# Global attention layer: first sequence loaded and normalised by halves, queries and keys projected by three passes of split operands

## The edit

The first sequence is loaded in two halves ahead of everything else, its statistics, inverse roots and normalisation go by halves, and the rest of the engines no longer wait for the band mask, which POOL builds after the inverse roots of the first two sequences. The loads of the local layer's weights go behind those of all sequences. For queries and keys, the transposed input is now held as a high part in PE's faster float32r format (one more copy by ACT for each half sequence) and the remainder (one subtraction by DVE for each half, at tiles 1 and 2), the weights likewise once, and each projection is three float32r passes instead of one float32 matmul. The values still use the float32 input.

```diff
...
@@ -216,6 +216,9 @@
                 return t + t // TPB + 1
             return bounded(t + (t >> 3) + 1, 1, BATCH * (TPB + 1) - 1)
+        xT_hi, xT_lo = w_qkv_hi[:, 0:SEQ], w_qkv_lo[:, 0:SEQ]
+        w_in_hi, w_in_lo = w_1_hi[:, 0:2 * DIM], w_1_lo[:, 0:2 * DIM]
+
         block = ctx.enter_context(nc.Block())
         x_t = x.rearrange("b (i p) c -> b p i c", p=P)
         out_t = out.rearrange("b (i p) c -> b p i c", p=P)
@@ -223,6 +226,8 @@
         @block.sync
         def _(sp):
+            sp.dma_start(xs[:, 0:GT, :], x_t[0][:, 0:GT, :]).then_inc(S["x_first"], DMA)
+            sp.dma_start(xs[:, GT:TPB, :], x_t[0][:, GT:TPB, :]).then_inc(S["x_ld"], DMA)
             sp.dma_start(w_in[:], W).then_inc(S["w_in_ld"], DMA)
             sp.dma_start(b_col[:], b[0:2 * DIM].rearrange("(s c) -> c s", s=2),
                          allow_slow_non_contiguous=True).then_inc(S["w_in_ld"], DMA)
@@ -256,13 +261,11 @@
                 assert len(loads) == WF_LOADS
                 load("wf_ld", loads)
-            for n in range(BATCH):
-                if n:
-                    sp.wait_ge(S["x_ld"], DMA * n)
+            for n in range(1, BATCH):
+                sp.wait_ge(S["x_ld"], DMA * n)
                 sp.dma_start(xs[:, n * TPB:(n + 1) * TPB, :], x_t[n]).then_inc(S["x_ld"], DMA)
-                if n == 0:
-                    load_attention_weights(0)
-
+
+            load_attention_weights(0)
             sp.dma_start(base[:, :, 0:2, :], xpos[:, :, 0:2, :]).then_inc(S["consts"], DMA)
             for s in (2, 3):
                 for h in (0, HALF):
@@ -356,21 +359,37 @@
         def _(pool):
             pool.memset(ident[:], 0.0).then_inc(S["iota0"], 1)
             pool.memset(causal[:], 0.0).then_inc(S["iota0"], 1)
-            pool.memset(band[:], 0.0).then_inc(S["iota0"], 1)
             pool.memset(half_neg[:], -0.5)
             pool.memset(neg_one[:], -1.0)
             pool.memset(sums[:], NORM_MIN2)
             pool.memset(mv3[:], 0.0)
             pool.memset(eps[:], LN_EPS).then_inc(S["zeroed"], 1)
-            pool.memset(ys[:, :, :].rearrange("p (n i) c -> p n i c", n=BATCH)[:, :, 0, :], 0.0).then_inc(S["zeroed"], 1)
-            pool.wait_ge(S["iota0"], 3)
+            pool.wait_ge(S["iota0"], 2)
             pool.affine_select(out=ident[:], in_=ident[:], compare_op=ALU.not_equal, fill=1.0, base=0,
                                pattern=[[-1, P]], channel_multiplier=1).then_inc(S["iota0"], 1)
             pool.affine_select(out=causal[:], in_=causal[:], compare_op=ALU.is_ge, fill=NEG, base=0,
                                pattern=[[-1, P]], channel_multiplier=1).then_inc(S["zeroed"], 1)
-            n = 4
+            def rsqrt(dst, src, wait, done, n):
+
+                pool.wait_ge(S[wait[0]], wait[1])
+                pool.tensor_tensor(dst, src, eps[:, 0:n], ALU.add).then_inc(S["pool_step"], 1)
+                pool.wait_ge(S["pool_step"], pstep(1))
+                pool.tensor_tensor(dst, dst, half_neg[:, 0:n], ALU.pow).then_inc(S[done], 1)
+
+            def pstep(k):
+                return pcount[0] + k
+            pcount = [0]
+            pool.wait_ge(S["zeroed"], 3)
+
+            for n, cols in enumerate((slice(0, GT), slice(GT, TPB), slice(0, TPB))):
+                pcount[0] = n
+                rsqrt(rstd[:, cols], mv[:, cols, 1], ("n_mv", n + 1), "n_rstd", cols.stop - cols.start)
+
+            pool.memset(band[:], 0.0).then_inc(S["iota0"], 1)
+            pool.memset(ys[:, :, :].rearrange("p (n i) c -> p n i c", n=BATCH)[:, :, 0, :], 0.0).then_inc(S["iota0"], 1)
+            n = 5
             for lo in (0, WINDOW):
                 for kind, own in ((0, 1), (1, 0), (2, 0)):
                     rows = band[lo:lo + WINDOW, kind, :].rearrange("p (h s c) -> p h s c", h=HEADS // 2, c=WINDOW)
@@ -386,30 +405,11 @@
                         pool.memset(rows[:, :, 1 - own, :], BAND_NEG).then_inc(S["iota0"], 1)
                     n += 1
             pool.wait_ge(S["iota0"], n)
-            pool.sem_inc(S["zeroed"], 1)
-
-            def rsqrt(dst, src, wait, done, n):
-
-                pool.wait_ge(S[wait[0]], wait[1])
-                pool.tensor_tensor(dst, src, eps[:, 0:n], ALU.add).then_inc(S["pool_step"], 1)
-                pool.wait_ge(S["pool_step"], pstep(1))
-                pool.tensor_tensor(dst, dst, half_neg[:, 0:n], ALU.pow).then_inc(S[done], 1)
-
-            POOL_A = 2 + 3 * SLOTS
-
-            def pstep(k):
-                return pcount[0] + k
-            pcount = [0]
-            pool.wait_ge(S["zeroed"], 5)
-
-
-            for n in range(2):
-                pcount[0] = n
-                rsqrt(rstd[:], mv[:, :, 1], ("n_mv", n + 1), "n_rstd", TPB)
+            pool.sem_inc(S["band_ok"], 1)
             def slot_norms(s, u, applied):
-                r, m, step = rstd3[:, u, :], nmean3[:, u, :], 2 + 3 * s
+                r, m, step = rstd3[:, u, :], nmean3[:, u, :], 3 + 3 * s
                 if applied is not None:
                     pool.wait_ge(S["a_oap"], applied)
                 pool.wait_ge(S["ln_mv"], s + 1)
@@ -517,7 +517,7 @@
         def _(act):
             A = act.activation
-            act.wait_ge(S["zeroed"], 5)
+            act.wait_ge(S["zeroed"], 3)
             A(warm[:], eps[:, 0:1], ACT.Exp)
             act.wait_ge(S["a_bcol"], 1)
@@ -526,6 +526,7 @@
                 act.wait_ge(S["ch_ps"], 8 * q + j + 1)
                 c = slice((j % 2) * BANK, (j % 2 + 1) * BANK)
                 if j < 2:
+                    A(xT_hi[:, c], bank(ps), ACT.Copy).then_inc(S["ch_hi"], 1)
                     done = A(xT[:, c], bank(ps), ACT.Copy)
                 elif j < 4:
                     done = A(qT[:, u, c], bank(ps), ACT.Identity, bias=b_col[:, 0:1], scale=ATT_SCALE)
@@ -736,13 +737,15 @@
                 return last
             dve.sem_inc(S["c_out_free"], 2)
-            dve.wait_ge(S["w_in_ld"], 3 * DMA)
-            V.tensor_scalar(b_col[:, 0:1], b_col[:, 0:1], ATT_SCALE, None, ALU.mult).then_inc(S["a_bcol"], 1)
-            dve.wait_ge(S["iota0"], 4)
-            V.tensor_copy(identb[:], ident[:]).then_inc(S["zeroed"], 1)
-            dve.wait_ge(S["zeroed"], 5)
             xt_ = lambda bt, i: xs[:, bass.ds(bt * TPB + i, 1), :].rearrange("p a c -> p (a c)")
             yt_ = lambda bt, i: ys[:, bass.ds(bt * (TPB + 1) + 1 + i, 1), :].rearrange("p a c -> p (a c)")
+
+            def x_low(q, h):
+
+                c = slice(h * BANK, (h + 1) * BANK)
+                dve.wait_ge(S["ch_hi"], 2 * q + h + 1)
+                dve.wait_ge(S["ch_a"], 6 * q + h + 1)
+                V.tensor_tensor(xT_lo[:, c], xT[:, c], xT_hi[:, c].bitcast(f32), ALU.subtract).then_inc(S["ch_lo"], 1)
             def v_out(q, u, j, ps):
@@ -751,21 +754,38 @@
                                 bank(ps).rearrange("p (i c) -> p i c", c=DIM),
                                 bv_all[:].unsqueeze(1).broadcast_to([P, 4, DIM]), ALU.add).then_inc(S["ch_v"], 1)
+            def first_stats(h):
+
+                dve.wait_ge(S["x_ld" if h else "x_first"], DMA)
+                stats(mv[:, h * GT:(h + 1) * GT], st[:, h * GT:(h + 1) * GT], lambda i: xs[:, h * GT + i, :], GT, h, "n_step").then_inc(S["n_mv"], 1)
+
             def sequence_stats(n):
                 dve.wait_ge(S["x_ld"], DMA * (n + 1))
-                stats(mv, st, lambda i: xs[:, n * TPB + i, :], TPB, n, "n_step").then_inc(S["n_mv"], 1)
-
-            def sequence_norm(n):
-                dve.wait_ge(S["n_rstd"], n + 1)
-                for i in range(TPB):
+                stats(mv, st, lambda i: xs[:, n * TPB + i, :], TPB, n + 1, "n_step").then_inc(S["n_mv"], 1)
+
+            def sequence_norm(n, tiles=range(TPB)):
+                dve.wait_ge(S["n_rstd"], n + 2 if n else tiles[0] // GT + 1)
+                for i in tiles:
                     if n and i in (0, 4):
                         dve.wait_ge(S["ch_ps"], 1 + i // 4)
                     V.tensor_scalar(xn[:, i, :], xs[:, n * TPB + i, :], mv[:, i, 0:1], rstd[:, i:i + 1],
                                     ALU.subtract, ALU.mult).then_inc(S["a_xn"], 1)
-            sequence_stats(0)
-            sequence_norm(0)
+            dve.wait_ge(S["iota0"], 3)
+            V.tensor_copy(identb[:], ident[:]).then_inc(S["zeroed"], 1)
+            dve.wait_ge(S["zeroed"], 3)
+            first_stats(0)
+            first_stats(1)
+            sequence_norm(0, range(0, GT))
+            sequence_norm(0, range(GT, TPB))
+            dve.wait_ge(S["w_in_ld"], 3 * DMA)
+            V.tensor_copy(w_in_hi, w_in[:, 0:2 * DIM]).then_inc(S["w_in_ok"], 1)
+            dve.wait_ge(S["w_in_ok"], 1)
+            V.tensor_tensor(w_in_lo, w_in[:, 0:2 * DIM], w_in_hi.bitcast(f32), ALU.subtract).then_inc(S["w_in_ok"], 1)
+            V.tensor_scalar(b_col[:, 0:1], b_col[:, 0:1], ATT_SCALE, None, ALU.mult).then_inc(S["a_bcol"], 1)
+            for h in range(2):
+                x_low(0, h)
             sequence_stats(1)
             def attention_weights_high(n):
```

(18 more changed lines are left out.)

## What the kernel has to compute

```python
def _L0_attn_ref(x, W, b):
    qkv = jnp.einsum('btc,cd->btd', x, W) + b
    q, k, v = jnp.split(qkv, 3, axis=-1)
    scale = 1.0 / math.sqrt(DK)                       # DK = 128, one head
    weights = jnp.einsum('btc,bTc->btT', q, k) * scale
    mask = jnp.tril(jnp.ones((T, T), dtype=jnp.float32))
    logits = jnp.where(mask == 0, jnp.float32(-9000000000000000.0), weights)
    attention = jax.nn.softmax(logits, axis=-1)
    return jnp.einsum('btT,bTc->btc', attention, v)

x = L0_attn_x                                         # (8, 1024, 128) float32
x = x + _layernorm(_L0_attn_ref(_layernorm(x), W, b))
x = x + _layernorm(_L0_ffn_ref(_layernorm(x), ...))
```

## Where the time went without the edit

| | |
|---|---|
| time, median of 3 | 1535.65 us (1535.3 to 1537.12) |
| profiled execution: time, span | 1537.7 us, 1535.9 us |
| busy in the span: PE, DVE, ACT, POOL | 94%, 87%, 80%, 67% |
| the chain that ended last: DVE, PE, issue, ACT | 40%, 37%, 14%, 7% |
| PE busy, 0 to 26 us (before the tiles of sequence 0) | 10.31 us |
| PE, DVE, ACT busy, 150 to 182 us (tiles of the global layer) | 31.76, 25.08, 21.95 of 32 us |

### One profiled run, no edit

How to read it: one execution, slowest core, us unless ns; L and a number is a source line. 1 busy time by engine, 2 the same in 40 slices (tenths; PEclk the granted TensorE clock), 3 DMA queues, 4 the chain that set the end, 5 groups by cost and what they waited for, 6 DMA issues and landing times.

```text
span 1535.9 us, 44429 instructions
## 1 busy us (share of the span) xinstructions
PE 1450.4 (94%) x15904; PEld 1185.6 (77%) x15904; DVE 1331.2 (87%) x3283; ACT 1223.6 (80%) x3857; POOL 1021.5 (67%) x1013
## 2 busy tenths in 40 slices
PE   5999996999999999999889979999999999998997
PEld 3777774778888888888778857888888888876886
DVE  4787777999999999999767779999999999995776
ACT  3667664889999999999744448999999999996886
POOL 4334345888888888888422167888888888882555
PEclk9999998999999999999999989999999999999999
DMA  5100000111221222221111202221221221211132
GB/s 163 27 1 1 1 5 6 41 44 45 45 46 45 46 46 59 45 45 43 36 35 36 56 20 58 45 45 45 45 45 45 58 46 45 45 42 32 45 74 69
DMA packets 125817, 66.09 MB, mean 43 GB/s; under 512 B 89460, under 2 KB 108832, under 8 KB 125600
## 3 DMA queue, kind: packets, MB, share of 16 engines
q1 hardware_dynamic: 125600, 63.24, 17.8%
HBM read 8.92 MB, written 4.19 MB: 9 GB/s over the span
## 4 chain that ended last, share of the span: by engine, by line
DVE 40%; PE 37%; issue 14%; ACT 7%; POOL 1%; ACTq 0%; POOLq 0%; DVEq 0%
DVE wnegmax L982 11%; DVE sums L956 10%; DVE region L966 10%; PE PS L1151 7%; ACT region L598 5%; PE PS L1219 5%; PE PS L1153 5%; PE PS L1152 4%; PE PS L1408 4%; PE PS L1189 4%; DVE region L977 4%; PE PS L1204 2%; PE PS L1172 2%; DVE hT_lo L948 2%; DVE ys L1000 2%
## 5 line engine op out<-in xcount | busy, mean ns | idle before, releaser
L456 POOL TENSOR_TENSOR rr<-ss,half_neg 128x16 f32<-128x16 f32 x128 | 372.6, 2911 | 142.5 <-DVE region L977 142.3
L615 ACT ACTIVATE region<-PS,wnegmax 128x128 f32<-128x128 f32 x1024 | 366.2, 392 | 1.1 <-DVE wnegmax L982 1.1
L434 POOL TENSOR_TENSOR region<-region 128x512 f32<-128x512 f32 x256 | 323.0, 1281 | 28.9 <-DVE region L966 28.8
L966 DVE TENSOR_TENSOR region<-PS,tab 128x1024 f32<-128x1024 f32 x256 | 312.3, 1220 | 26.2 <-ACT region L598 12.3
L615 ACT ACTIVATION_READ_ACCUMULATOR region<-PS,wnegmax 128x1 f32 x1024 | 238.0, 232 | 0.0
L1151 PE MATMUL PS<-w_qkv_hi,hT_hi 128*128 128x512 f32 x384 | 178.3, 464 | 28.4 <-DVE hT_lo L948 17.0
L598 ACT ACTIVATE region<-PS 128x512 f32<-128x512 f32 x256 | 153.9, 602 | 49.5 <-PE PS L1153 49.2
L993 DVE TENSOR_TENSOR region<-region,PS 128x512 f32<-128x512 f32 x256 | 176.0, 688 | 8.8
L982 DVE TENSOR_REDUCE wnegmax<-PS 128x4 f32<-128x512 f32 x256 | 174.4, 682 | 3.8 <-PE PS L1328 3.8
L1288 PE MATMUL PS<-ident,region 128*128 128x128 f32 x1024 | 154.4, 273 | 6.8 <-DVE region L993 5.0
L630 ACT ACTIVATE region<-PS 128x512 f32<-128x512 f32 x256 | 156.2, 611 | 5.2 <-PE PS L1288 5.2
(11 more groups left out here) (137 smaller groups left out, 3252.6 us busy)
## 6 DMA issues: line engine op xcount, KB each, us to landing
region<-region SPq DMA_DIRECT2D x254, 128.0 KB, 2.3
xs<-in_L_attn_x SPq DMA_DIRECT2D x8, 512.0 KB, 4.0
region<-ys SPq DMA_DIRECT2D x128, 32.0 KB, 1.7
region<-ys SPq DMA_DIRECT2D x32, 128.0 KB
out<-ys SPq DMA_DIRECT2D x16, 256.0 KB, 2.4
region<-ys SPq DMA_DIRECT2D x128, 28.0 KB, 1.8
region<-ys SPq DMA_DIRECT2D x32, 112.0 KB
region<-ys SPq DMA_DIRECT2D x128, 3.8 KB, 2.0
```

Source lines behind the costliest of these rows:

```text
L434: return pool.tensor_tensor(halves(rsum[:, s * INNER:(s + 1) * INNER]), halves(terms[:, s, 0, :]), halves(terms[:, s, 1, :])[:, :, ::-1, : ...
L456: pool.tensor_tensor(rr[:], ss[:, t % 2, :], half_neg[:], ALU.pow).then_inc(S["rr_ok"], 1)
L615: last = A(wprob[:, r, g, :], bank(3 + r, P, g * P), ACT.Exp, bias=wnegmax[:, h:h + 1], accum_out=wrowsum[:, u, 4 * r + g:4 * r + g + 1])
L966: V.tensor_tensor(terms[:, s].rearrange("p a (h d) -> p a h d", d=DH), bank(s).rearrange("p (h d) -> p h d", d=DH).unsqueeze(1).broadcast_ ...
```

## A guess before measuring

The prediction took PE's pace to bound the global layer's middle (31.76 of 32 us busy) and a chain of waits its opening. Terms 5.3 + 5 - 5, about 5.5 us saved, gave 1530.0 us, range 1525.0 to 1535.5.

## Timing with the edit

About level: a run takes 0.22% more time than it did.

The change is slower: 1539.41 us median (1536.84 to 1542.81, 7 runs) against 1536.76 us before (7 runs, the three of the table above among them), ratio 1.0022 with a 95% interval of 1.0012 to 1.0033. The traced execution of the change is the shortest of its seven (1536.84 us) and the traced one of before a long one (1537.7 us), so their spans, 1535.1 and 1535.9 us, don't show the difference; marks inside the two traces, times at which the same instruction starts, do.

A forecast was written before the change was run, and what follows sets the result against it.

The forecast's parts named there:

- an opening shorter by 5.3 us: Global layer's opening: earlier statistics and transposes bring the first row maximum from 26.81 to about 20 us; net 5.3 us saved.
- 5 us gained: Middle, seven sequences: three passes take about 0.85 us instead of 1.02 per projection, about 0.18 for each of 28.
- The loss in the middle: ACT's extra 0.60 us copy ahead of tiles 1 and 2's exponentials delays PE: 0.75 us per sequence, 5 us lost.
- DVE's subtractions fit where it waits for POOL: Middle sequences: DVE's two subtractions fit into its present waits for POOL; no cost was counted for them.
- 1.5 us given back later: After the opening: POOL builds the band just when the first tiles want their inverse roots, giving back about 1.5 us.
- The counter-case: Whole kernel: copies cost 8.4 us, subtractions delay row maxima by 3, opening gives only 4; time about 1538 us.

## Looking back

### Why the prediction was wrong

The forecast was 1530.0 us, faster by about 5.5: an opening shorter by 5.3 us, and in the middle 5 us gained by faster projections against 5 us lost to an extra copy. Measured were 1539.41 us against 1536.76.

- **Main cause.** Splitting the operands costs 9.3 us by the traces, more than the 7.9 us that the new loading gains. With the loading alone and float32 projections the kernel took 1530.56 us, 5.58 less than the kernel before; with the split added it took 1539.41, 2.65 more than the kernel before, so the split costs 8.2 us by the medians. By the traces, at the first row maximum of the last sequence, the change stands 9.3 us behind the kernel with the loading alone and 1.43 behind the kernel before: 3.4 us are lost in the opening (22.27 against 18.90 us, first row maximum), 1.4 in sequence 0 and 0.76 in each of six more.
- **The step that failed: "5 us gained" by the shorter projections.** The pass was sized well: the three take 0.70 us instead of 0.86, 0.16 less where the forecast had 0.18. But PE's 31.76 busy of 32 us was read as PE's setting the pace. After each projection comes the product of probabilities and values, whose weight loads wait for ACT's copy of the transposed probabilities; that wait, 0.65 us in the trace before, ends when the copy ends, however short the projection in front of it is. With one float32 matmul put back among the copies the kernel took 1539.39 us, the same, and 28.89 us for a sequence against 28.88. With copy and subtraction both taken out of the loop and the three passes left, a sequence took 28.11 us against 28.12 before. The term was 0, not 5. The trace of before had the sign of it, idle time on the weight-load queue, but the rows that the forecast rests on didn't hold it, and the busy share of PE's matmuls doesn't show it.
- **The loss in the middle, 0.75 us for each sequence, was right, and so was its mechanism.** It measured 0.76. It is ACT's high copy, ahead of the exponentials of tiles 1 and 2: PE's wait for them grew from 0.44 to 0.93 and from 0.33 to 0.62 us. Without DVE's subtraction the loss stayed at 0.76; with copy and subtraction both out it was gone.
- **That DVE's subtractions fit where it waits for POOL was right only beside the copy.** With the high copy out and the subtraction in, a sequence still lost 0.32 us, most of it since POOL's inverse root took 1.24 instead of 0.85 us next to a subtraction that began before it, and ACT waits for that root. From sequence 6 to 7 of that kernel the root began first and took 0.85 us, and the loss was 0.08.
- **The opening: 5.3 us forecast, 3.9 measured.** The forecast had the first row maximum at about 20 us and 1.5 us given back later. It came at 22.27 us: DVE's normalisation of the second sequence took 4.41 instead of 2.14 us while POOL wrote the band. The collision was foreseen at the wrong place: its price was put on the first tiles' inverse roots (1.5 us), not on DVE. With the two memsets moved ahead the normalisation took 2.68 us and the row maximum came at 20.51. The 3.03 us in which PE then stood idle were followed by a lower granted clock (0.57 over 24 to 28 us); sequence 0 lost 1.42 us instead of the 0.75 that it lost in the kernel with the two memsets moved ahead, where the granted clock was 1.00 there. So the opening was worth 4.54 - 0.67 = 3.9 us.
- **The counter-case came near by luck.** The forecast named about 1538 us as what would speak most strongly against it: full copies in each sequence (8.4 us), delayed row maxima (3 us), an opening of 4 us and still 5 us gained by the passes. The copies cost 5.3 us, the subtractions nothing beside them, and the passes gained nothing; only the opening was as said.
- **What stays open.** The terms by the traces sum to -3.9 + 7 x 0.76, about +1.4 us at the first row maximum of the last sequence; the medians say +2.65 (by the interval 1.8 to 5.1). In the local layers, whose arithmetic is unchanged, the two traces move by over 2 us against each other (from +1.4 to -0.9), for example where the granted clock over 890 to 925 us is 0.85 before and 0.95 after. The remaining 1.2 us were not traced to an instruction. In all seven changed kernels the difference from the kernel before is 0.1 to 2.3 us worse by the medians than at that row maximum (2.3 with the loading alone), so something after it may cost time in them all; no run separates it.

The two collisions, the normalisation beside the memsets and the inverse root beside the subtraction, agree with what the Trainium skill says ("SBUF — State Buffer", section "Who interferes with whom"): when a DVE instruction is in a mode that uses both port pairs, which a `tensor_scalar` within SBUF can enter, it and a GpSimd instruction contend, and whichever issues first fully blocks the other for its whole length; and a DVE instruction with two SBUF inputs contends with a GpSimd instruction that reads SBUF. Here the normalisation, which started 0.09 us behind the first memset, grew from 2.14 to 4.41 us, and the inverse root beside a two-input subtraction from 0.85 to 1.24 us.

### What to carry to other kernels

A busy PE is no proof that a shorter matmul pays: look at the instruction behind it, and at whose end its weight loads wait for; here that was another engine's copy that runs beside the matmul. Price a split of operands by its copies where they stand in the chain (two copies of 0.5 us of ACT's pace ahead of exponentials cost 0.76 us in a sequence; four projections shorter by 0.16 us could have repaid 0.64 at most), and time loading and arithmetic changes apart, since here the first alone is worth 0.4%. Work that is moved out of the way on POOL should be set against what DVE does at its new place.

### What the runs showed of the hardware

- In the change a DVE tensor_scalar that otherwise takes 0.34 us began at 16.74 us, beside two POOL memsets (1.38 and 0.95 us, from 16.65 to 18.91 us), and took 2.25 us; beside the small selects alone, with the memsets moved, the eight tensor_scalars took 2.68 us instead of 2.14.
- POOL's inverse root (a power of 128x3 numbers) took 1.24 to 1.37 us when a DVE subtraction of two SBUF operands (0.68 us) had begun 0.02 to 0.16 us before it, and 0.85 us when the root had begun first: ten cases of the one and, from sequence 6 to 7, two of the other, in the kernel without the high copy as in the change.
- In the middle of the global layer float32r passes of 128x512 follow each other every 0.23 us; a float32 matmul of that shape takes two passes of 0.43 us.
- In the opening the same passes take nearly twice as long, though the profile's granted clock reads 1.00 there: float32r passes start 0.43 us apart from 12.49 to 16.76 us in the change, and the eight float32 passes before took 6.64 us. So the granted clock of these first stretches doesn't tell the pace; the spacing of the passes does.
- In the change PE waited 3.03 us for the first exponential, and the granted clock of the stretch from 24 to 28 us, after PE had resumed, was 0.57: part of it ran at 1.2 GHz instead of 2.4. With one float32 matmul for each projection among the copies the wait was 1.96 us and the granted clock of that stretch 0.57, too. With the two memsets moved ahead the wait was 1.32 us, and the granted clock from 22 to 30 us 1.00.
